# Half of a residual loaded one layer earlier, into a buffer whose last reader is gone

## What was changed

The first four of the eight residual loads go into `xn_f` instead of `Br`, and are issued by ScalarE after h1's first two Gelus, once w2 has finished reading `xn_f`. The other four stay where they were. VectorE reads the residual from the place where it now lies and writes the sum to `Br` as before; and the copy of the next pass's normalised tokens into `xn_f` waits until all sixteen projection groups have been taken out.

```diff
+    def res_in(oc):
+        tile = xn_f if oc < 4 else Br
+        return tile[:, 2 * oc:2 * oc + 2, :].rearrange("p a b -> p (a b)").bitcast(F32)
...
                 if p:
                     v.wait_ge(p_u2, 64 * p)
+                    v.wait_ge(d_pr, 16 * p)
                 v.tensor_copy(out=xn_f[:, :, g * P:(g + 1) * P],
...
                     v.scalar_tensor_tensor(out=res(r), in0=PSF[:, r % 4, :],
-                                           scalar=vec["bproj"][:, oc:oc + 1], in1=res(r),
+                                           scalar=vec["bproj"][:, oc:oc + 1],
+                                           in1=res_in(oc)[:, sub * N:(sub + 1) * N],
...
+            def load_residual(p, oc):
+                s.dma_start(out=res_in(oc), in_=xf_in[oc * P:(oc + 1) * P, p * T:(p + 1) * T]).then_inc(
+                    xr[oc], 16)
...
+                    if oc == 0:
+                        s.wait_ge(p_u2, 64 * (p + 1))
+                        for r in range(4):
+                            load_residual(p, r)
...
-                for oc in range(CH):
-                    s.dma_start(out=Br[:, 2 * oc:2 * oc + 2, :].rearrange("p a b -> p (a b)").bitcast(F32),
-                                in_=xf_in[oc * P:(oc + 1) * P, p * T:(p + 1) * T]).then_inc(xr[oc], 16)
+                for r in range(4, CH):
+                    load_residual(p, r)
```

## What the kernel has to compute

```python
xn = layernorm(x)
qkv = xn @ Wqkv.T + bqkv                    # 16 heads of 64; 16 tokens per sequence, masked softmax
attn = softmax(mask + q @ k.T / 8) @ v
h = silu(xn @ w1.T * w1_s) * (xn @ w2.T * w2_s)   # 1024 -> 4096
h = gelu(h @ h1.T * h1_s)                          # 4096 -> 4096
h = gelu(h @ h2.T * h2_s)                          # 4096 -> 4096
out = x + (attn @ Wproj.T + bproj) + h @ w3.T * w3_s   # 4096 -> 1024
```

## The kernel as it stood

| | before |
|---|---|
| time, median of 3 runs | 5438.63 us |
| the profiled execution's own time | 5436.38 us |
| its span (core 7; all cores 5421.3 to 5434.4) | 5434.4 us |
| TensorE (PE) busy | 5382.5 us, 99% |
| ScalarE (ACT) busy | 1089.6 us, 20% |
| VectorE (DVE) busy | 821.9 us, 15% |
| HBM read, written | 536.96 MB, 117.44 MB |

### Profiler output for the unedited kernel

The page is one execution under the profiler, slowest core; times in us unless marked ns, Lnnn a source line. Parts: engine busy times, 40 slices in busy tenths (PEclk is TensorE's granted clock), DMA queues, the critical chain, the costliest instruction groups (busy, mean ns, idle before and its releaser), DMA issues.

```text
span 5434.4 us, 61790 instructions; the slowest of 8 cores (5421.3 to 5434.4 us)
## 1 busy us (share of the span) xinstructions
PE 5382.5 (99%) x25856; PEld 2446.8 (45%) x25856; DVE 821.9 (15%) x1056; ACT 1089.6 (20%) x2156; POOL 60.8 (1%) x121
## 2 busy tenths in 40 slices
PE   7999999999999999999999999999999999999999
PEld 3444444444444444444444444444444444444444
DVE  4530000003352000000335200000034520000001
ACT  1741011010174110110027300100102721101100
POOL 1000000000000000000000000000000000000000
PEclk9999999999999999999999999999999999999999
DMA  7566666668221222222422222222242122222222
GB/s 175 136 156 154 155 148 154 152 152 216 92 78 70 78 78 78 77 72 77 152 81 78 78 78 78 73 75 78 78 155 86 63 86 76 73 77 78 78 85 102
DMA packets 83694, 557.75 MB, mean 103 GB/s; under 512 B 9616, under 2 KB 9696, under 8 KB 21984
## 3 DMA queue, kind: packets, MB, share of 16 engines
q1 hardware_dynamic: 56448, 406.87, 21.0%
q0 software_dynamic: 14304, 100.79, 11.3%
q10 hardware_dynamic: 12672, 46.14, 2.4%
HBM read 536.96 MB, written 117.44 MB: 120 GB/s over the span
## 4 chain that ended last, share of the span: by engine, by line
PE 98%; DMA 1%; DVE 0%; issue 0%; ACTq 0%; DVEq 0%; ACT 0%; SPq 0%
PE PSF L264 95%; PE PSF L340 2%; DMA Br<-xf 1%; PE PSF L306 0%; DMA Br<-x 0%; PE PSF L291 0%; PE PSB L276 0%; DVE Br L511 0%; DVE stats L393 0%; ACTq L598 0%; DVE stats L394 0%; DVE xn_f L414 0%; DVE Br L405 0%; DVE QA L487 0%; DVE Br L518 0%
## 5 line engine op out<-in xcount | busy, mean ns | idle before, releaser
L264 PE MATMUL PSF<-Ar,wbuf 128*128 128x512 bf16 x10240 | 2215.4, 379 | 0.0
L264 PE MATMUL PSF<-Br,wbuf 128*128 128x512 bf16 x8192 | 1768.8, 379 | 0.0
L264 PEld LDWEIGHTS PSF<-Ar,wbuf 128*128 128x128 bf16 x10240 | 1001.0, 98 | 1202.5
L264 PEld LDWEIGHTS PSF<-Br,wbuf 128*128 128x128 bf16 x8192 | 801.6, 98 | 966.5
L264 PE MATMUL PSF<-xn_f,wbuf 128*128 128x512 bf16 x5120 | 1121.2, 380 | 4.1 <-DVE xn_f L414 2.5
L264 PEld LDWEIGHTS PSF<-xn_f,wbuf 128*128 128x128 bf16 x5120 | 496.2, 98 | 601.9 <-issue 9.3
L511 DVE SCALAR_TENSOR_TENSOR Br<-PSF,v_bproj,Br 128x512 f32<-128x512 f32 x64 | 46.3, 748 | 3620.0 <-DMA Br<-xf 2693.0
L593 ACT ACTIVATE Ar<-PSF,v_h2s 128x512 bf16<-128x512 f32 x256 | 176.5, 690 | 1591.6 <-PE PSF L264 1591.6
L587 ACT ACTIVATE Br<-PSF,v_h1s 128x512 bf16<-128x512 f32 x256 | 176.5, 689 | 1561.2 <-PE PSF L264 1561.2
L461 DVE SCALAR_TENSOR_TENSOR Ar<-PSF,v_w2s,Br 128x512 bf16<-128x512 f32 x256 | 191.3, 750 | 381.8 <-PE PSF L264 360.4
L578 ACT ACTIVATE Br<-Br,nmax 128x128 f32<-128x128 f32 x512 | 200.1, 392 | 1.3
(11 more groups left out here) (44 smaller groups left out, 663.5 us busy)
## 6 DMA issues: line engine op xcount, KB each, us to landing
wbuf<-h_bf SPq DMA_DIRECT2D x192, 1024.0 KB, 4.9
wbuf<-w_bf SPq DMA_DIRECT2D x72, 1024.0 KB, 5.0
wbuf<-h POOLq DMA_DIRECT2D x64, 1024.0 KB, 9.9
h_bf<-wbuf SPq DMA_DIRECT2D x64, 1024.0 KB, 3.9
wbuf<-w POOLq DMA_DIRECT2D x24, 1024.0 KB, 12.2
w_bf<-wbuf SPq DMA_DIRECT2D x24, 1024.0 KB, 7.2
wbuf<-wqkv_bf SPq DMA_DIRECT2D x18, 1024.0 KB, 6.0
Br<-xf ACTq DMA_DIRECT2D x32, 512.0 KB, 12.6
```

What stands on the lines that cost most here:

```text
L264: mm = pe.matmul(out=PSF[:, n % 4, :], lhsT=weights(i, kc, jj), rhs=rhs[:, kc, sub * N:(sub + 1) * N], start=(kc == 0), stop=(kc == nk - 1))
```

## Forecast, written ahead of the run

TensorE, busy for 99% of the span, was taken to set the end. On core 7, 13.5 us of waiting plus 5.2 us of clock gave 18.7 us, to about 5416; the median was forecast at 5420 us, range 5413 to 5429.

## Measured

About level: a run takes 0.37% less time than it did.

Three of eight executions of the changed kernel took 5417.4 to 5418.8 us, four of eight of the kernel before 5437.7 to 5440.2 us: the ratio of these is 0.9963 with a 95% interval of 0.9949 to 0.9976, so the change makes the kernel 0.37% faster, by 20 us. The medians over all eight executions of each, 5728.94 us after and 5539.58 us before, are no measure of the change, because the other five after (5677.81 to 6031.25 us, with a mean granted clock of 0.89 to 0.95 on the slower die) and the other four before (5638.97 to 6408.28 us) were slow executions, which both kernels have.

A forecast was written before the change was run, and what follows sets the result against it.

The forecast's parts named there:

- the step from core 7's span to the median of all executions: Whole kernel: core 7 goes from 5434.4 to about 5416 us, so the median goes from 5438.6 to 5420 us.
- TensorE stands until the first loads land: Projection ending each pass: TensorE, only four groups ahead of VectorE, waits for residual loads, 13.5 us on core 7.
- The pause also costs clock: Projections of the first three passes: granted clock 0.95, 0.94 and 0.94, worth about 1.6, 1.8 and 1.8 us.
- The sum of 18.7 us for core 7: Core 7, whole span: 13.5 us of waiting plus 5.2 us of clock saved, from 5434.4 to about 5416 us.
- The cores should meet near 5417 us: End of the kernel: core 4, at 5421.3 us already, waits less and gains less, so cores meet near 5417 us.
- The other four loads start where they did and should land in time: Projection: the four late loads have eight groups more time and only themselves in the queue; no wait expected.
- The 2 MB more during h1 fall where weight loads have time to spare: h1: the added 2 MB fall where a weight load takes 9.9 us and is asked for three units ahead.
- the way to slower: First pass's h1: early loads hold up weights until TensorE stands for two landings of 12.6 us, giving 5445 us.

## Review

### Why the prediction was right in its sum, and where it failed

The main cause: TensorE's four-group lead over VectorE ran out in the projection while VectorE waited for the first loads of the residual, 13.5 us in all on core 7, and the change has these loads done long before. The kernel became faster by 20 us (ratio 0.9963, 0.9949 to 0.9976). The mechanism was forecast rightly; what failed is the step from core 7's span to the median of all executions (last point of the list). With the loads put into the new buffer but issued at the old time, it took 5436.8 to 5438.2 us, as before; with two of eight loads early it took 5417.9 to 5419.6 us, like the change with four; without any residual 5418.2 to 5418.8 us.

- TensorE stands until the first loads land, 13.5 us on core 7 over four passes: right. The wait of TensorE for the residual adds is gone on all eight cores; before it was 4.3 to 14.9 us.
- The pause also costs clock, 5.2 us on core 7: right, and seen directly. The forecast took it from the granted clock of the first three passes' projections, 0.95, 0.94 and 0.94. Behind the pause of 4.00 us in the second pass the granted clock is 0.53 for 3.6 us, behind that of 3.75 us in the first it is 0.62 over 4.5 us. On core 7, 96 matmuls behind the pause took 22.57 us in the second and in the third pass, against 20.88 us in the last, where the pause was 0.27 us, and in the first pass 48 took 12.21 us against half of 20.88: 1.69 + 1.69 + 1.77 = 5.15 us.
  The Trainium skill's page "TensorE: Matmul & The Clock Gate" (section "What's actually happening") names 1.2 GHz and 2.4 GHz as the gate's two levels; by them the granted clock of 0.53 over 3.6 us is almost the lower one, and the trace agrees.
- The sum of 18.7 us for core 7 was 19.4 us. A term was missing: a run of 32 matmuls takes 7.07 us when it ends in a pause and 6.91 us when the next one follows, so each of the six pauses cost 0.16 us more, about 1 us in all. 13.5 + 5.15 + 0.96 = 19.6 us.
- The cores should meet near 5417 us: they met, at 5414.3 to 5415.8 us. The cores that had waited less (4.3 us on core 4) gained less (5.7 us), those that had waited more (14.0 us on core 3) gained more (19.6 us).
- The other four loads start where they did and should land in time: right. In the changed kernel VectorE's adds wait only for PE on every core, never for a load. With six loads left in the old place VectorE did wait for one six times on core 7, and even then TensorE waited on no core.
- The 2 MB more during h1 fall where weight loads have time to spare: right. In the first pass's h1 and h2, 361 to 1245 us of core 7, PE is busy for 884.0 of 884 us at a granted clock of 1.00. But the forecast's price of a weight load there, 9.9 us, is a median over h1 and h2 of the first pass. On core 7 the unit asked for at 376 us, among the new loads, took 17.5 us to land, where the same one took 12.8 us in the kernel before, and one unit lasts TensorE 13.8 us. With units asked for three ahead, TensorE did not stand. So the way to slower, h1's weights held up, did not come about.
- "The median of 5438.6 becomes 5420 us", range 5413 to 5429 us: this step failed. It took the gain of core 7 over into the median of all executions, and so put at nothing, without a reason, what a lower granted clock over part of an execution adds, although one of the three executions behind the 5438.6 us had taken 6408.28 us. The median over all eight executions is 5728.94 us, far outside the range. In one of the five long executions cores 0 to 3, with a mean granted clock of 0.999, had spans of 5414.0 to 5416.1 us, and cores 4 to 7, at 0.925, of 5821.2 to 5823.2 us. The one profile of such an execution, from the run with a lead of 41 us, shows where the clock was low: on core 0 the granted clock was 0.81 to 0.82 up to 850 us and 1.00 from 900 us on, and its span 5555.4 us, against 5414.5 us on core 7 beside it, with a mean of 0.999. The unchanged kernel has such executions too, and its median over eight came out at 5539.58 us; what lowers the clock was not tried. The executions without this took 5417.4 to 5418.8 us, 1 to 3 us below the forecast.

What stays open: whether one early load of the eight would do, and what besides its length decides whether a pause costs clock, were not tried.

### What to carry to other kernels

When TensorE stands for another engine's load at the head of a stage, it can be enough to bring the first tiles earlier: count how many groups the PSUM banks let TensorE run ahead, and give the lead to the tiles that fall inside that. Here two of eight did as much as four (5417.9 to 5419.6 us against 5417.4 to 5418.8). A lead a few times the landing time is enough: on core 7 41 us, with landings of 8.4 us in the median and 15.3 us at most, did what 870 us did. The Trainium skill's page "DMA: Bandwidth & Descriptors" (section "Rules for kernel authors") says to issue a DMA early and to wait for it late; the runs here agree, 5418.5 us with the lead against 5436.8 us without.

Price a pause of TensorE by what comes behind it too: a pause of 4.00 us cost 5.85 us here, where the granted clock fell behind it.

### What the runs showed of the hardware

Pauses of about the same length did not all cost the same clock, and a shorter one can cost what a longer one does not. All of these are pauses in the projection. On core 7 of the kernel before, a pause of 4.00 us was followed by 96 matmuls in 22.57 us; in the run with the loads at the old time, a pause of 3.85 us by 96 in 23.54 us, where 20.88 us is full speed. On core 5 of the kernel before, a pause of 3.59 us was followed by 96 in 20.88 us, at a granted clock of 1.00; on core 4 one of 2.50 us by 64 in 15.66 us (0.53 over the first 3.6 us), where 13.97 us is full speed.

The cores of one chip lost 4.3 to 14.9 us to the same eight loads, with the same program: cores 1, 4 and 6 least, cores 0, 3, 5 and 7 most. In the run with the loads at the old time it was cores 1, 3, 4 and 6 (5.0 to 5.8 us) against 0, 2, 5 and 7 (12.4 to 16.5 us). The loss goes by neighbours. In the 18 executions of the kernel before that were timed beside the experiments, the two cores of each pair (0 and 1, 2 and 3, 4 and 5, 6 and 7), wherever their die had a mean granted clock of at least 0.998, ended 10.7 to 15.6 us apart, and which of the two was late changed from execution to execution; with the change they end at most 2.1 us apart. In the third pass of the kernel before, the one of each pair that reached the projection first stood 0.5 to 0.9 us there, the other 3.1 to 4.0 us. So the two seem to compete for the transfers; in what was not tried.
